# An f32 router product with its matrix stationary in four column groups of TensorE and tokens moving, summed by a folded identity

## What was changed

The router's matrix becomes the stationary operand: for each of the four blocks k of 128 features, 16 columns padded with zeros to 32 (`SLOT`) are loaded, the 256 tokens of the chunk move, and the result goes to partitions 32k to 32k+31 of the first transpose bank (`PARTS`). Each of the four products is a group of its own (`start` and `stop` both set). ScalarE copies the four parts, 128 x 256, to `lg_parts`. One step later TensorE takes the parts as stationary operand and moves `fold` over them, an identity of 128 folded to 16 columns, which adds the four parts and turns them back to tokens in partitions. VectorE's first copy now writes `lg` itself, so that the second copy goes; the two best of a chunk are chosen one chunk later, and the transposes of a chunk wait for the copy of the parts.

```diff
@@ -20,6 +20,7 @@
 D = 256
 DM = D // P
 E_SH, E_RT = 2, 16
+SLOT = P // HK
 K_TOP = 2
 N_AD, RANK = 8, 16
 AR = N_AD * RANK
@@ -149,7 +150,7 @@
             return views
 
 
-        wt, at_, bmt, wr = carve([((2, HK, H), F16), ((2, HK, AR), F16), ((H,), F32), ((HK, E_RT), F32)])
+        wt, at_, bmt = carve([((2, HK, H), F16), ((2, HK, AR), F16), ((H,), F32)])
 
         acc0, acc1, pref = carve([((TT, E_RT), F32)] * 3)
 
@@ -189,7 +190,9 @@
         idx_b = sb("idx_b", [P, B], I32)
         mask = sb("mask", [P, B])
         lg = sb("lg", [P, TT, E_RT])
-        lg_c = [sb(f"lg_c{s}", [P, NT, E_RT]) for s in range(2)]
+        wr = sb("wr", [P, HK, SLOT])
+        fold = sb("fold", [P, E_RT])
+        lg_parts = sb("lg_parts", [P, CHUNK])
         best_c = [sb(f"best_c{s}", [P, NT, 8]) for s in range(2)]
         best_i_c = [sb(f"best_i_c{s}", [P, NT, 8], U32) for s in range(2)]
         best = sb("best", [P, TT, K_TOP])
@@ -245,6 +248,7 @@
 
         bank = [ctx.enter_context(nc.psum_tensor(f"bank{i}", [P, 512], F32)) for i in range(8)]
         XA, COND, XPOSE, LOGIT = bank[0], bank[1:3] + bank[6:8], bank[3:5], bank[5]
+        PARTS = XPOSE[0][:, 0:CHUNK]
         PRE, TOT, INV, TILE_E = bank[6], bank[7], bank[0], bank[5]
         UP, DOWN = bank[1:3], bank[3:5]
         R_XT, R_UP, R_MT, R_DN = [bank[0], bank[5]], bank[6:8], bank[2:0:-1], bank[3:5]
@@ -272,6 +276,7 @@
         xpose_ready, condT_ready = sem("xpose_ready"), sem("condT_ready")
         rows_stored, condT_stored = sems("rows_stored"), sems("condT_stored")
         logit_ready, logit_copied, best_ready = sem("logit_ready"), sem("logit_copied"), sem("best_ready")
+        parts_ready, parts_copied, fold_ready = sem("parts_ready"), sem("parts_copied"), sem("fold_ready")
         place_found, top_ready = sem("place_found"), sem("top_ready")
         onehot_ready, prefix_ready = sem("onehot_ready"), sem("prefix_ready")
         shifted_ready, exp_ready = sem("shifted_ready"), sem("exp_ready")
@@ -345,7 +350,7 @@
             for k in range(HK):
                 sp.dma_start(w_in[:, k, :], WT[:, k, :]).then_inc(w_block[k], 16)
             sp.dma_start(flat(act_in[1][:]), chunk_T(xT, 1)).then_inc(act_loaded[1], 16)
-            for dst, src in ((bmt, BmT), (wr, w_r)):
+            for dst, src in ((bmt, BmT), (wr[:, :, 0:E_RT], w_r)):
                 sp.dma_start(dst, src).then_inc(w_cond, 16)
             for u, (dst, src) in enumerate(((arrived(0), sh_up), (spare, sh_dn))):
                 sp.dma_start(dst, src).then_inc(w_shared[u], 16)
@@ -682,9 +687,16 @@
                     nc.scalar.copy(hid[s][:, :, t * P:(t + 1) * P],
                                    XPOSE[t][:].rearrange("p (k t) -> p k t", k=HK)).then_inc(condT_ready, 1)
 
+            def parts(c):
+                act.wait_ge(parts_ready, c + 1)
+                if not (isinstance(c, int) and c == 0):
+                    act.wait_ge(logit_ready, c)
+                nc.scalar.copy(lg_parts[:], PARTS).then_inc(parts_copied, 1)
+
             def cond_step(i, s, first=False):
                 c = 2 * i + s
                 cond_T(c - 1, i - 1 + s, 1 - s, first)
+                parts(c - 1)
                 cond_rows(i, s, first and s)
 
             act.dma_start(sc_col[:], scal).then_inc(w_mask, 16)
@@ -700,11 +712,13 @@
             lot_sums(1)
             act.wait_ge(scale_ready, 2)
             high_shared(0)
+            parts(1)
             cond_rows(1, 0)
             high_x(4, 0)
             cond_T(2, 1, 0)
             lot_sums(3)
             high_shared(1)
+            parts(2)
             cond_rows(1, 1)
             for i in range(2, A_HALF // 2):
                 for s in range(2):
@@ -715,6 +729,7 @@
                     else:
                         for e in (9 + 4 * s, 11 + 4 * s):
                             lot_sums(e)
+                    parts(2 * i + s - 1)
                     cond_rows(i, s)
             def routed_step(i, s, more=True):
                 c = 2 * i + s
@@ -733,6 +749,7 @@
             act.wait_ge(scale_ready, 3)
             for e in range(2):
                 high_routed(e)
+            parts(NC // 2 - 1)
             cond_rows(A_HALF // 2, 0)
             routed_step(A_HALF // 2, 1)
             with act.Fori(A_HALF // 2 + 1, A_HALF - 1) as i:
@@ -766,7 +783,9 @@
             gelus(0, 0, SH_FIRST, early=True, blocks=range(1))
             cond_T(NC - 1, A_HALF - 1, 1)
             high_condT(1, 1, C_EARLY, early=True)
-            gelus(0, 0, SH_FIRST, early=True, blocks=range(1, EM))
+            gelus(0, 0, SH_FIRST, early=True, blocks=range(1, 2))
+            parts(NC - 1)
+            gelus(0, 0, SH_FIRST, early=True, blocks=range(2, EM))
             high_hid(0, 0, SH_FIRST, early=True)
             gelus(1, 1, SH_FIRST, early=True, blocks=range(1))
             high_condT(2, 0, C_EARLY, early=True)
@@ -852,6 +871,9 @@
             link(nc.vector.tensor_scalar(ad_i[:], part_i[:], RANK.bit_length() - 1, None, ALU.logical_shift_right))
             link(nc.vector.tensor_copy(ad_f[:], ad_i[:]))
             link(nc.vector.tensor_copy(part_f[:], part_i[:]))
+            dve.wait_ge(consts, 1)
+            nc.vector.tensor_reduce(fold[:], ident[:].rearrange("p (k e) -> p e k", e=SLOT)[:, 0:E_RT, :], AX_X, ALU.add).then_inc(fold_ready, 1)
+            nc.vector.memset(wr[:, :, E_RT:], 0.0).then_inc(logit_copied, 1)
             link(nc.vector.tensor_scalar(mask[:], idx_b[:], ad_f[:], sc_col[:], ALU.is_equal, ALU.mult))
 
             def mask_xa(c, s):
@@ -864,15 +886,14 @@
 
             def top(c, s):
                 dve.wait_ge(logit_ready, c + 1)
-                nc.vector.tensor_copy(lg_c[s][:], LOGIT[:, 0:NT * E_RT].rearrange("p (t e) -> p t e", t=NT)).then_inc(logit_copied, 1)
-                dve.wait_ge(logit_copied, c + 1)
-                nc.vector.tensor_copy(lg[:, bass.ds(c * NT, NT), :], lg_c[s][:])
+                nc.vector.tensor_copy(lg[:, bass.ds(c * NT, NT), :], LOGIT[:, 0:NT * E_RT].rearrange("p (t e) -> p t e", t=NT)).then_inc(logit_copied, 1)
+                dve.wait_ge(logit_copied, c + 2)
                 for t in range(NT):
-                    nc.vector.max(best_c[s][:, t, :], lg_c[s][:, t, :]).then_inc(best_ready, 1)
+                    nc.vector.max(best_c[s][:, t, :], lg[:, c * NT + t, :]).then_inc(best_ready, 1)
                 dve.wait_ge(best_ready, c * NT + NT)
                 nc.vector.tensor_copy(best[:, bass.ds(c * NT, NT), :], best_c[s][:, :, 0:K_TOP])
                 for t in range(NT):
-                    nc.vector.max_index(best_i_c[s][:, t, :], best_c[s][:, t, :], lg_c[s][:, t, :]).then_inc(place_found, 1)
+                    nc.vector.max_index(best_i_c[s][:, t, :], best_c[s][:, t, :], lg[:, c * NT + t, :]).then_inc(place_found, 1)
                 dve.wait_ge(place_found, c * NT + NT)
                 nc.vector.tensor_copy(chosen[:, :, bass.ds(c * NT, NT)],
                                       best_i_c[s][:, :, 0:K_TOP].rearrange("p t r -> p r t")).then_inc(top_ready, 1)
@@ -963,7 +984,8 @@
                 x_scales(c + 2, s)
                 for at in lots[2:] if masked else lots[1:]:
                     lot_maxima(at)
-                top(c - 1, 1 - s)
+                if c > 1:
+                    top(c - 2, s)
 
             def low_linear(dst, src, n, hi, half):
                 dve.wait_ge(lin_half, half)
@@ -1058,6 +1080,7 @@
             row_max(NC - 1, 1)
             dve.wait_ge(c_chunk_ready, NC)
             nc.vector.tensor_reduce(col(largest, C_ALL), c_chunk[:], AX_X, ALU.max).then_inc(largest_ready, 1)
+            top(NC - 2, 0)
             low_early(1)
             top(NC - 1, 1)
             dve.wait_ge(top_ready, NC)
@@ -1299,6 +1322,8 @@
                     mm(COND[NT * s + t][:], xam[s][:, t * P:(t + 1) * P], bmt, start=False, stop=True).then_inc(cond_ready, 1)
 
             def cond_transposes(c, s, first=False):
+                if not first:
+                    pe.wait_ge(parts_copied, c)
                 for t in range(NT):
                     pe.wait_ge(rows_ready, NT * c + t + 1)
                     if not first:
@@ -1310,15 +1335,22 @@
             def router_products(c, s, first=False):
                 pe.wait_ge(condT_ready, NT * c + NT)
                 if not first:
-                    pe.wait_ge(logit_copied, c)
+                    pe.wait_ge(parts_copied, c)
+                for k in range(HK):
+                    last = mm(PARTS[k * SLOT:(k + 1) * SLOT, :], wr[:, k, :], hid[s][:, k, :], start=True, stop=True)
+                last.then_inc(parts_ready, 1)
+
+            def router_sums(c):
+                pe.wait_ge(parts_copied, c + 1)
+                pe.wait_ge(logit_copied, c + 1)
                 for t in range(NT):
-                    for k in range(HK):
-                        last = mm(LOGIT[:, t * E_RT:(t + 1) * E_RT], hid[s][:, k, t * P:(t + 1) * P], wr[:, k, :],
-                                  start=(k == 0), stop=(k == HK - 1))
```

(6 more changed lines are left out.)

## What the kernel has to compute

```python
# x: 64 x 64 tokens of 512; one adapter index for each of the 64 sequences
H = einsum('btd,od->bto', x, W)
xa = einsum('btd,brd->btr', x, A[idx])
cond = H + einsum('btr,bor->bto', xa, Bm[idx]) * s[idx]          # 4096 x 512
sh_mid = gelu(einsum('th,ehd->ted', cond, Wsh_up))               # 2 shared experts, D = 256
shared = einsum('ted,edh->th', sh_mid, Wsh_down)
probs = softmax(cond @ W_router)                                 # 4096 x 512 times 512 x 16, f32
top_v, top_i = top_k(probs, 2)
gate = sum(one_hot(top_i, 16) * top_v[..., None], axis=1)
rt_mid = gelu(einsum('th,ehd->ted', cond, Wrt_up))               # 16 routed experts
routed = einsum('ted,edh->th', rt_mid * gate[:, :, None], Wrt_down)
out = x + shared + routed
```

## Where the time went without the edit

| | us |
|---|---|
| median of three runs | 670.91 |
| lowest and highest | 668.86, 675.23 |
| the profiled execution | 667.12 |
| its span in the profile | 665.3 |
| PE busy | 628.8 (95%) |
| PE weight loads busy | 434.2 (65%) |
| VectorE busy | 427.9 (64%) |
| ScalarE busy | 322.8 (49%) |
| GpSimd busy | 169.9 (26%) |

### One profiled run, no edit

One profiled execution on the slowest core, in us unless ns is written; L12 is line 12 of the kernel. 1 busy time (PEld: TensorE's weight loads), 2 busy tenths in 40 slices (PEclk: granted clock), 3 DMA queues, 4 the chain that ended last, 5 costly groups with the idle time before them and its releaser, 6 DMA issues.

```text
span 665.3 us, 13366 instructions
## 1 busy us (share of the span) xinstructions
PE 628.8 (95%) x4140; PEld 434.2 (65%) x4141; DVE 427.9 (64%) x820; ACT 322.8 (49%) x487; POOL 169.9 (26%) x254
## 2 busy tenths in 40 slices
PE   7999999999999999899999999999999976998795
PEld 4556666666675776577777777777777743755462
DVE  3788989999789854355555555555555424769385
ACT  2257576767856223355555555555555422332230
POOL 1000000000010021233333333333333073476450
PEclk8999999999999999899999999999999996998899
DMA  7999954343352344755555555555545396598856
GB/s 288 374 382 419 357 211 151 148 145 118 127 190 81 111 161 155 244 169 164 164 161 158 158 158 161 160 163 163 167 159 162 135 329 215 188 344 295 342 151 228
DMA packets 49909, 135.62 MB, mean 204 GB/s; under 512 B 6048, under 2 KB 6048, under 8 KB 47584
## 3 DMA queue, kind: packets, MB, share of 16 engines
q1 hardware_dynamic: 38160, 97.83, 39.5%
q0 software_dynamic: 11440, 37.50, 20.6%
q10 hardware_dynamic: 288, 0.03, 0.0%
HBM read 86.31 MB, written 49.02 MB: 203 GB/s over the span
## 4 chain that ended last, share of the span: by engine, by line
PE 79%; DVE 9%; issue 3%; DMA 3%; another core or an unknown queue 3%; ACT 2%; POOL 0%; SPq 0%; ACTq 0%; POOLq 0%
PE bank L1462 15%; PE bank L1443 15%; PE bank L1291 12%; PE bank L1371 8%; PE bank L1384 8%; PE bank L1427 5%; PE bank L1299 4%; PE bank L1278 3%; PE bank L1316 3%; PE bank L1452 3%; DVE rtw L1208 2%; PE bank L1307 2%; DMA act_in<-xT 2%; PE bank L1357 1%
## 5 line engine op out<-in xcount | busy, mean ns | idle before, releaser
L1166 DVE SCALAR_TENSOR_TENSOR region<-bank,scale,region 128x512 f16<-128x512 f32 x79 | 59.3, 751 | 118.7 <-ACT region L794 118.7
L1462 PE MATMUL bank<-rtw,tmp 128*128 x474 | 116.5, 382 | 0.3 <-DVE tmp L1174 0.3
L1443 PE MATMUL bank<-rtw,region 128*128 x948 | 116.7, 273 | 0.0
L1371 PE MATMUL bank<-act_in,shw 128*128 128x256 f16 x768 | 92.4, 280 | 16.3 <-ACT tmp L752 7.5
L1443 PEld LDWEIGHTS bank<-rtw,region 128*128 128x128 f16 x948 | 93.0, 98 | 10.3
L1371 PEld LDWEIGHTS bank<-act_in,shw 128*128 128x128 f16 x768 | 76.4, 100 | 32.1 <-issue 10.8
L1384 PE MATMUL bank<-shw,hid 128*128 128x512 f16 x384 | 88.6, 387 | 5.9 <-DVE rtw L1233 5.3
L570 POOL DMA_INDIRECT region<-xc_dram,slot_idx x79 | 78.0, 988 | 61.3 <-POOL slot_idx L567 61.3
L590 POOL DMA_INDIRECT rtw<-r_dram,pos x64 | 67.0, 1048 | 68.0 <-issue 36.3
L801 ACT ACTIVATE region<-bank,un_dn 128x512 f32<-128x512 f32 x79 | 54.3, 687 | 56.5 <-PE bank L1462 55.2
L1462 PEld LDWEIGHTS bank<-rtw,tmp 128*128 128x128 f16 x474 | 46.6, 98 | 39.3 <-issue 1.9
(11 more groups left out here) (161 smaller groups left out, 800.9 us busy)
## 6 DMA issues: line engine op xcount, KB each, us to landing
r_dram<-region SPq DMA_DIRECT2D x79, 256.0 KB
rtw<-rt_w SPq DMA_DIRECT2D x16, 1024.0 KB, 11.6
act_in<-xT SPq DMA_DIRECT2D x16, 512.0 KB, 5.1
xc_dram<-rows SPq DMA_DIRECT2D x16, 512.0 KB, 3.4
xcT_dram<-hid SPq DMA_DIRECT2D x16, 512.0 KB, 2.9
rtw<-x_rows SPq DMA_DIRECT2D x15, 512.0 KB, 4.7
rtw<-xcT_dram SPq DMA_DIRECT2D x10, 512.0 KB
out<-rtw SPq DMA_DIRECT2D x9, 512.0 KB
```

Source lines behind the costliest of these rows:

```text
L1166: nc.vector.scalar_tensor_tensor(xgT[s][:, 1], R_XT[s][:].rearrange("p (k t) -> p k t", k=HK), col(scale, C_ALL).bitcast(F32), xgT[s][:, 0 ...
L1371: last = mm(UP[em % 2][:, 0:CHUNK], shw[:, e, w0:w0 + P], actT[s][:, xp, k, :], start=(k == 0 and n == 0), stop=(k == HK - 1 and n == 2))
L1443: last = mm(R_UP[s][:, 0:D], xgT[s][:, xp, k, :], rtw[:, bass.ds(e, 1), w0:w0 + D].rearrange("p a d -> p (a d)"), start=(k == 0 and n == 0 ...
L1462: last = mm(R_DN[s][:], midT[s][:, xp, m, :], rtw[:, bass.ds(e, 1), w0:w0 + H].rearrange("p a h -> p (a h)"), start=(m == 0 and n == 0), s ...
```

## Timing with the edit

The edit cost 1.1% of the run time.

The changed kernel takes 680.53 us against 672.42 us (medians of 26 runs each): ratio 1.0108, 95% interval 1.006 to 1.0155, 1.1% slower. Every ratio in this document is taken over the fast runs of both kernels alone, while the medians are over all runs, so a quotient of two medians can differ from it by some tenths of a per cent (here 1.012).

What follows compares the result with a forecast made beforehand. TensorE was taken to bound the conditioning stage at 10.87 us a chunk; router and fold would change 16 chunks by +8, -2 (likeliest) or -13 us, the last cut to about -9 by VectorE. Forecast 668 us, range 660 to 679.

Steps and rivals of the forecast that it cites:

- In the middle of the stage TensorE is the bound, so what the router costs is paid in full: Conditioning stage, 20 to 180 us: TensorE's steps follow each other, 10.87 us a chunk, with one wait of 0.41 us.
- DMA and ScalarE have slack: Conditioning stage: neither bounds it; ScalarE idles 6 of 20 us and gains a copy under 0.59 us a chunk.
- PE should seldom wait: At the fold, TensorE rarely waits, since the fold comes 3 us after the router's parts.
- VectorE needs about 10.4 us, so the gain stops there in the last eight chunks: Chunks that split the routed weights: VectorE, 10.2 us busy plus 0.43 waiting less a 0.18 copy, caps the gain at 0.45 us.
- The sum built on it: Over 16 chunks, VectorE's limit cuts the best router saving from -13 to about -9 us.
- three sums: Router plus 0.43 us fold, against 1.70 a chunk: 2.23, 1.55 or 0.88; over 16 chunks +8, -2, -13 us.
- the middle one: Router: column groups overlap but one matmul's two records may not; five slots, 1.12 us, 1.55 with fold; held likeliest.
- the third case: Router: all four column groups run together, 0.45 us, 0.88 with the fold, -0.82 a chunk.
- The strongest way to the other side: Router: column groups run one after another and each change between groups and whole array costs a drain: 679 us.
- The stated result: Whole kernel: 668 us, range 660 to 679; faster by over 1% 0.30, within 1% 0.43, slower 0.27.
- Choosing one chunk later adds none; the counts before the sort may slip by a microsecond: Stage's end: one top-two moves by a chunk, none added; counts may slip a microsecond, under shared matmuls.

## Looking back

### Why the prediction was wrong

**The main cause.** The change made TensorE wait, at the head of its step, for the end of VectorE's. The fold writes the only PSUM place of the logits and waits for VectorE's copy of the logits before; VectorE does that copy near the end of its step. The waits add up to 13.6 us (eight of 11.6 in the steps, one of 1.96 at the stage's end), and behind the longest one (5.5 us) twelve products ran at half the clock (5.28 us for 2.75). With the same fold moved behind both tiles' products, nothing else changed, the kernel took 670.96 us against 677.09 before (ratio 0.9909), where the changed kernel has 1.0108. And one such wait put alone into the kernel before made that slower, 680.54 us against 677.09 (ratio 1.0056).

**"In the middle of the stage TensorE is the bound, so what the router costs is paid in full": right.** Where no wait hit, a chunk went from 10.87 to 10.21 us.

**"DMA and ScalarE have slack": wrong for DMA where it mattered.** The DMA engines' busy share in the trace of before was 1.03 from 40 to 60 us (0.43 from 120 to 140). In the full stretch a transfer of tokens reached VectorE late, and the longest wait grew out of that. That the full share made the transfer late wasn't tried.

**The step that failed: "PE should seldom wait".** The prediction asked only whether ScalarE's copy of the parts would be there for the fold, with 3 us of slack, and that held. It didn't ask what else the fold waits for. The diff shows it: `router_sums` waits on `logit_copied` for the copy of the chunk before. The trace of before showed how narrow that would be. VectorE's copy stood at 131.12 us and TensorE's first tile product, the place where the fold went, at 131.49. Before, the same copy was waited for only at the router's block, which began at 137.54 us. So a dependence with 6.4 us of slack became one with 0.4 us, and TensorE was made to reach it earlier by what the change saved. Moving the fold 2.6 us later cut the long wait from 5.51 to 2.58 us and ended the seven short ones in the steps.

**Which part of the loss is which.** One chunk, in which VectorE was late for a transfer of tokens, took 19.05 us for 10.99. Against a chunk without a wait (10.21), that is 5.68 us around the wait (5.51 of it idle), 2.48 of slow products, 0.48 of a slow fold and 0.2 of slow transposes. Before, TensorE was running ahead of that lateness and lost 0.12. Six later chunks, in which VectorE also makes the routed low halves, took 11.36 us for 10.87. There the wait closed a ring: fold, first tile, transposes, ScalarE's copies and high halves, VectorE's low halves, its copy, next fold. With the fold moved behind the first tile's products they took 10.25 us, so neither VectorE's work nor ScalarE's was the limit. That each link of the ring costs what the timeline shows is read from the trace and was not tried link by link.

**"VectorE needs about 10.4 us, so the gain stops there in the last eight chunks": wrong.** With the wait out of the way the later chunks ran at 10.20 us. Busy time plus present waits was taken for a floor; VectorE's waits on ScalarE's halves shrank from 6.5 us in the stage to 1.2. The sum built on it had a slip as well: eight chunks at 0.82 us and eight at 0.45 give -10, not -9.

**The price of the router: the wrong case was held likeliest.** The prediction had three sums, 2.23, 1.55 and 0.88 us a chunk against 1.70, and took the middle one, in which the two records of an f32 matmul hold up the queue. The chip ran two rounds of four records: 0.57 us from start to start against the 0.45 of the third case; all in one group took 1.84. The fold took 0.37 (63.04 to 63.41 in a chunk without a wait), for 0.43 in the sum. Ahead of the parts the array goes over from products on all 128 columns to products on groups of 32, and the products before them last 2.68 us to the next block's start for 2.59: 0.09 us not in the sum. In all 0.57 + 0.37 + 0.09 = 1.03 for 1.70, and the measured saving is 0.66 to 0.67 a chunk. The Trainium skill, "TensorE: Matmul & The Clock Gate", Part 3, "Measured speedup vs the span model", gives 2.38 times for three column tiles of 32 with 512 columns moving. Here four f32 tiles with 256 columns gave 1.84/0.57 = 3.2 times, so the trace agrees that such groups run together. The Trainium skill, "TensorEngine Tiling (Array Packing)", "Key Properties", states that a change of tiling mode drains the engine; the 0.09 us is consistent with a drain but wasn't taken apart.

**"The strongest way to the other side", 679 us by groups one after another and drains.** The number lay near the outcome and the mechanism was wrong: the groups run together, and 0.09 us a chunk is all that shows for a change of shape. With all four products in one group, so really one after another, a single run took 690.35 us against 677.09, and a chunk 11.48 us for 10.87.

**The stated result**, 668 us with 660 to 679, missed 680.53 because of the wait. With the fold moved out of its way the change was worth 0.9%, 6.1 us of medians, more than the 3 us forecast; the forecast rested on a router price and a floor for VectorE that were both too high, so a number near it would have been luck. It was less than sixteen chunks at 0.67 us, 10.7: eleven chunks gained 7.4 us, but VectorE's lateness still held one chunk to 11.62 us, and the wait at the stage's end stayed.

**"Choosing one chunk later adds none; the counts before the sort may slip by a microsecond": half right.** TensorE's wait ahead of the counts grew from 0.90 to 1.87 us. But the fold at the stage's end brought the wait of 1.96 us for the same copy of VectorE, which the prediction put at nothing.

### What to carry to other kernels

When a change moves an instruction to another place in an in-order engine's stream, list every wait it carries, those on its output buffer's last reader too, and for each read from the trace how long before that place the event comes now. Here the slack, not the work, decided. Where one engine's last act of a step releases another's first, lateness of the one is paid by the other: put such a consumer late in the step, which won 2% here, or give it a second buffer, which wasn't tried. And when a profile puts a wait down to an engine, check it against the program's own waits: of two events 0.01 us apart it named the one that the program didn't wait for.

When small matmuls are packed into column groups, count the copy and the fold as well. Here the packed product went from 1.70 to 0.57 us, and 0.46 of the 1.13 us won went back to the fold and the change of shape.

### What the runs showed of the hardware

Four f32 matmuls in four column groups run as two rounds of four records, 0.57 us together for 256 columns; the first four start within 0.03 us, so the two records of one matmul don't hold up the next group's. With a single group they take 1.84 us.

TensorE's clock was granted in full (1.00) from 61.73 to 180.91 us in the changed kernel and 0.82 on average over 42.68 to 61.73. After 5.5 us of idle it ran the fold and a tile's twelve products at 0.50, the 1.2 GHz level: the clock gave the wait of 5.51 us a tail of 2.5 us. After the waits of 0.65 to 1.15 us no slowing shows (a tile 2.75 us as always). In the kernel before with the wait added, the twelve products took 4.45 us behind 2.49 us of waiting (0.60 granted on average) and 2.76 us behind 1.61. The length of the wait alone doesn't tell: at the stage's end the first twelve products of the shared experts took 1.47 us behind 1.96 us of waiting in the changed kernel (1.00 granted), and 2.72 us behind 1.91 in the kernel with the fold moved ahead of the parts (0.54). Why is open.
